# Quantised layers: the rounded values are read as 16-bit integers and split straight into fp16 parts

## The edit

The rounded value's low 16 bits are read as an int16, at a stride of two, in place of subtracting the rounding constant. For each hidden pair VectorE makes the high part of the first block and both low parts, ScalarE the high part of the second; each multiplies by the weight row's scale as it reads. GpSimd's pass over the hidden layer is gone, and so are the clamps of the hidden layer, the input and both weights. The input's high part is a plain fp16 rounding (it was made by adding and taking off a larger constant, in two passes), and the first layer's operands are fp16 where they were bf16.

```diff
@@ -98,6 +98,7 @@
 
         W = sb("weight_slots", [P, SHIFT + E * EW])
         Wh = W[:].bitcast(F16)
+        Wi = W[:].bitcast(I16)
 
         def chunks(ap, c):
             return ap.rearrange("p (c n) -> p c n", c=c)
...
@@ -117,7 +118,7 @@
         at += FC * D
         wout = chunks(W[:, at:at + FC * D], FC)
         at += FC * D
-        win_q = W[:, at:at + DC * FF // 2].bitcast(BF16).rearrange("p (c f) -> p c f", c=DC)
+        win_q = W[:, at:at + DC * FF // 2].bitcast(F16).rearrange("p (c f) -> p c f", c=DC)
         at = raw(2)
         fgate = chunks(W[:, at:at + NX], DC)
         igate = chunks(W[:, at + NX:at + 2 * NX], DC)
@@ -134,6 +135,11 @@
 
             g = raw(5) - FC * TOK + 2 * m * BLK
             return W[:, g:g + 2 * BLK]
+
+        def hid_whole(b, f):
+
+            g = raw(5) - FC * TOK + (b * FC + f) * BLK
+            return Wi[:, 2 * g:2 * g + 2 * BLK].rearrange("p (n w) -> p n w", w=2)[:, :, 0]
 
         def hid_halves(m):
 
@@ -157,7 +163,7 @@
         owner_f = W[0:1, a5:a5 + (JT + 1) * E].rearrange("p (j e) -> p j e", e=E)
         a6 = SHARED_SLOT * EW - NX - ROW
         assert a6 >= a5 + 3 * DC * D
-        xq = W[:, a6:a6 + NX].bitcast(BF16).rearrange("p (h c t) -> p h c t", h=2, c=DC)
+        xq = W[:, a6:a6 + NX].bitcast(F16).rearrange("p (h c t) -> p h c t", h=2, c=DC)
         hT = chunks(W[:, a6:a6 + NX], DC)
         blank = W[:, a6 + NX:a6 + NX + ROW]
 
...
@@ -474,8 +478,6 @@
                 G.tensor_scalar(wout[:, f, :], wout[:, f, :], wstat[:, 6, f:f + 1], ROUND, ALU.mult, ALU.add)\
                     .then_inc(wq_step, 1)
             pool.wait_ge(wq_step, FC)
-            G.tensor_scalar(wout, wout, ROUND + 127.0, ROUND - 128.0, ALU.min, ALU.max).then_inc(wq_step, 1)
-            pool.wait_ge(wq_step, FC + 1)
             G.tensor_scalar(wout_q, wout, -ROUND, 1.0, ALU.add, ALU.mult).then_inc(woutq_ready, 1)
             pool.wait_ge(wtop_part, 1)
             G.partition_all_reduce(wtop[:, 1:2], wtop[:, 0:1], P, ABSMAX).then_inc(wtop_all, 1)
@@ -488,12 +490,6 @@
             pool.wait_ge(hmax_part, 1)
             G.partition_all_reduce(amax[:, 43:44], amax[:, 42:43], P, ABSMAX).then_inc(hmax_all, 1)
 
-
-            pool.wait_ge(wsf_ready, 1)
-            for n in range(NB * FC):
-                pool.wait_ge(hclamp, n // 2 + 1)
-                G.tensor_scalar(hid(*divmod(n, FC)), hid(*divmod(n, FC)), -ROUND, wsf[:, n % FC:n % FC + 1],
-                                ALU.add, ALU.mult).then_inc(hscaled, 1)
 
             full_max(0)
 
@@ -598,16 +594,17 @@
                   scale=gsc[:, f:f + 1]).then_inc(gelu_done, 1)
 
             act.wait_ge(hsc_ready, 1)
-            for m in range(PAIRS_H + 2):
+            for m in range(PAIRS_H + 1):
                 if m < PAIRS_H:
                     A(hid_pair(m), hid_pair(m), ACT.Identity, bias=big[:, 0:1], scale=sc[:, 4:5]).then_inc(hround, 1)
-                if m >= 2:
-
-                    act.wait_ge(hscaled, 2 * (m - 1))
-                    if m >= 4:
-                        act.wait_ge(hq_ready, m - 3)
-                    A(hid_halves(m - 2)[:, :, 0, :], hid_pair(m - 2).rearrange("p (q n) -> p q n", q=2), ACT.Copy)\
-                        .then_inc(hhigh, 1)
+                if m >= 1:
+                    if m == 1:
+                        act.wait_ge(wsf_ready, 1)
+                    act.wait_ge(hround, m)
+                    if m >= 3:
+                        act.wait_ge(hq_ready, m - 2)
+                    b, f = divmod(2 * (m - 1) + 1, FC)
+                    A(hid_halves(m - 1)[:, 1, 0, :], hid_whole(b, f), ACT.Copy, scale=wsf[:, f:f + 1]).then_inc(hhigh, 1)
 
             def gates(n):
                 b, c = divmod(n, DC)
@@ -747,7 +744,6 @@
                 ins = V.tensor_scalar(win_raw[:, f, :], win_raw[:, f, :], wstat[:, 2, f:f + 1], ROUND, ALU.mult,
                                       ALU.add)
             then(ins)
-            then(V.tensor_scalar(win_raw, win_raw, ROUND + 127.0, ROUND - 128.0, ALU.min, ALU.max))
             V.tensor_scalar(win_raw, win_raw, ROUND, None, ALU.subtract).then_inc(winq_ready, 1)
 
             n = 0
@@ -769,9 +765,7 @@
             for b in range(NB):
                 t = slice(b * BLK, (b + 1) * BLK)
                 dve.wait_ge(xround, b + 1)
-                then(V.tensor_scalar(x0[:, :, t], x0[:, :, t], ROUND - 32768.0, ROUND + 32767.0, ALU.max, ALU.min))
-                then(V.tensor_scalar(x0_hi, x0[:, :, t], ROUND, ROUND256, ALU.subtract, ALU.add))
-                then(V.tensor_scalar(xq[:, 0, :, t], x0_hi, ROUND256, None, ALU.subtract))
+                then(V.tensor_scalar(xq[:, 0, :, t], x0[:, :, t], ROUND, None, ALU.subtract))
                 V.scalar_tensor_tensor(xq[:, 1, :, t], x0[:, :, t], ROUND, xq[:, 0, :, t], ALU.subtract,
                                        ALU.subtract).then_inc(xq_ready, 1)
             def maxima(slot, half, down):
@@ -822,15 +816,18 @@
 
             def split_hidden(m):
 
-                if m < PAIRS_H:
-                    dve.wait_ge(hround, m + 1)
-                    V.tensor_scalar(hid_pair(m), hid_pair(m), ROUND + 32767.0, ROUND - 32768.0, ALU.min, ALU.max)\
-                        .then_inc(hclamp, 1)
-                if m >= 2:
-                    dve.wait_ge(hhigh, m - 1)
-                    halves = hid_halves(m - 2)
-                    V.tensor_tensor(halves[:, :, 1, :], hid_pair(m - 2).rearrange("p (q n) -> p q n", q=2),
-                                    halves[:, :, 0, :], ALU.subtract).then_inc(hq_ready, 1)
+                halves = hid_halves(m)
+                b, f = divmod(2 * m, FC)
+                dve.wait_ge(hround, m + 1)
+                V.tensor_scalar(halves[:, 0, 0, :], hid_whole(b, f), wsf[:, f:f + 1], None, ALU.mult)\
+                    .then_inc(hhigh_own, 1)
+                dve.wait_ge(hhigh_own, m + 1)
+                V.scalar_tensor_tensor(halves[:, 0, 1, :], hid_whole(b, f), wsf[:, f:f + 1], halves[:, 0, 0, :],
+                                       ALU.mult, ALU.subtract)
+                dve.wait_ge(hhigh, m + 1)
+                f += 1
+                V.scalar_tensor_tensor(halves[:, 1, 1, :], hid_whole(b, f), wsf[:, f:f + 1], halves[:, 1, 0, :],
+                                       ALU.mult, ALU.subtract).then_inc(hq_ready, 1)
 
             def drain_x1(b):
                 dve.wait_ge(xb_ready, DC)
@@ -882,11 +879,11 @@
                         low_halves(e, e + 1, units[place:place + 1], high=True)
 
             dve.sem_inc(low_done, 2)
-            for m in range(PAIRS_H + 2):
+            dve.wait_ge(wsf_ready, 1)
+            for m in range(PAIRS_H):
                 split_hidden(m)
-                if m >= FC and m % (FC // 2) == 2:
-                    drain_x1(m // (FC // 2) - 2)
-            drain_x1(NB - 2)
+                if m >= 6 and m % (FC // 2) == 2:
+                    drain_x1(m // (FC // 2) - 1)
             drain_x1(NB - 1)
             dve.wait_ge(ld_shared, 16)
             for half in range(2):
```

More of the change, by code:

```diff
@@ L21 @@
 BF16 = mybir.dt.bfloat16
+I16 = mybir.dt.int16
 I32 = mybir.dt.int32
@@ L65 @@
 ROUND = 1.5 * 2.0 ** 23
-ROUND256 = ROUND * 256
 EPS = 1e-8
@@ L217, in adaln_ffn_moe @@
         h = work[:, I:2 * I]
-        x0_hi = chunks(work[:, 0:DC * BLK], DC)
         x1r = chunks(work[:, 0:4 * D], 4)
@@ L273, in adaln_ffn_moe @@
         hround = sem("hround")
-        hclamp = sem("hclamp")
-        hscaled = sem("hscaled")
+        hhigh_own = sem("hhigh_own")
         hhigh = sem("hhigh")
```

## What the kernel has to compute

```python
def quantize_w8_per(w, axis):
    amax = jnp.clip(jnp.max(jnp.abs(w), axis=axis, keepdims=True), 1e-08, None)
    scale = 127.0 / amax
    w_q = jnp.clip(jnp.round(w * scale), -128.0, 127.0) / scale
    ...
def quantize_a16(x):
    amax = jnp.clip(jnp.max(jnp.abs(x)), 1e-08, None)
    scale = 32767.0 / amax
    x_q = jnp.clip(jnp.round(x * scale), -32768.0, 32767.0) / scale
    ...
def _L0_ffn_ref(x, W_in, b_in, W_out, b_out):
    W_in_sim = quantize_w8_per(W_in, axis=0)     # 256 x 1024
    W_out_sim = quantize_w8_per(W_out, axis=1)   # 1024 x 256, one scale for each row
    x_sim = quantize_a16(x)                      # 2048 tokens x 256
    hidden = jax.nn.gelu(x_sim @ W_in_sim + b_in, approximate=False)
    hidden_sim = quantize_a16(hidden)            # 2048 tokens x 1024
    return hidden_sim @ W_out_sim + b_out
...
x = x + _L0_ffn_ref(_L0_cond_ref(x, cond_1024, L0_cond_weight), ...)
x = x + _L1_ffn_ref(_L1_cond_ref(x, ...), ...)
```

## Baseline

| what | us |
|---|---|
| time, median of 3 (range) | 737.85 (736.46 to 740.03) |
| span of the profiled execution | 733.9 |
| first input rounding done, VectorE begins the input split | 30.8 |
| input split done on VectorE, four blocks | 47.4 |
| 32 maxima of the hidden blocks on VectorE | 50.5 to 69.5 |
| 128 products of the first layer on TensorE, 29.2 us in all | 34.7 to 63.9 |
| last GELU done on ScalarE | 64.7 |
| hidden rounding begins on ScalarE | 70.9 |
| last part of the layer's output added on VectorE | 125.3 |
| maxima of the shared expert's weights done on VectorE | 131.7 |
| first gate product of the recurrence on GpSimd | 145.9 |
| scan of the recurrence begins on VectorE | 168.6 |
| busy, whole span: TensorE / VectorE / ScalarE / GpSimd | 619.3 / 541.6 / 403.9 / 261.5 |

### Profiler output for the unedited kernel

How to read it: one execution, slowest core, us unless ns; L and a number is a source line. 1 busy time by engine, 2 the same in 40 slices (tenths; PEclk the granted TensorE clock), 3 DMA queues, 4 the chain that set the end, 5 groups by cost and what they waited for, 6 DMA issues and landing times.

```text
span 733.9 us, 12863 instructions
## 1 busy us (share of the span) xinstructions
PE 619.3 (84%) x3787; PEld 389.4 (53%) x3791; DVE 541.6 (74%) x1050; ACT 403.9 (55%) x593; POOL 261.5 (36%) x270
## 2 busy tenths in 40 slices
PE   5594577992599869878839999999999999999993
PEld 2242123440546546545526666666666666666663
DVE  2899578848889896988827888878798878743331
ACT  2596674441156335455516666666666666666662
POOL 2052895095225740147751312222222222222112
PEclk9898699996599968999969999999999999999999
DMA  8960001310000145112357445222121221212111
GB/s 298 363 234 22 1 0 62 144 43 29 1 0 2 14 142 205 15 52 82 81 195 266 111 120 190 37 29 35 29 36 29 30 35 29 36 29 36 15 14 22
DMA packets 26556, 57.09 MB, mean 78 GB/s; under 512 B 3072, under 2 KB 22784, under 8 KB 25120
## 3 DMA queue, kind: packets, MB, share of 16 engines
q1 hardware_dynamic: 16864, 45.01, 17.3%
q0 software_dynamic: 9664, 11.74, 10.5%
HBM read 37.45 MB, written 19.29 MB: 77 GB/s over the span
## 4 chain that ended last, share of the span: by engine, by line
PE 51%; DVE 22%; POOL 14%; issue 9%; ACT 3%; DMA 1%; POOLq 0%; DVEq 0%; ACTq 0%
PE ps L1290 27%; PE ps L1313 14%; PE ps L1324 5%; POOL weight_slots L495 5%; POOL moved_rows L556 3%; DVE small L807 3%; PE ps L1264 2%; DVE weight_slots L915 2%; DVE work L1068 2%; DVE weight_slots L904 1%; DVE h_T L1091 1%; PE ps L1281 1%; DVE weight_slots L923 1%; POOL weight_slots L512 1%; DVE weight_slots L926 1%
## 5 line engine op out<-in xcount | busy, mean ns | idle before, releaser
L1290 PE MATMUL ps<-weight_slots,xT 128*128 (+1 forms) x1344 | 280.5, 364 | 4.7 <-ACT xT L661 2.4
L528 POOL DMA_INDIRECT out_rows<-yb,idx x56 | 95.0, 1696 | 304.3 <-ACT yb L657 235.1
L1290 PEld LDWEIGHTS ps<-weight_slots,xT 128*128 128x128 f16 x1344 | 131.0, 98 | 134.7 <-issue 3.9
L1313 PE MATMUL ps<-weight_slots,h_T 128*128 (+1 forms) x1176 | 141.9, 277 | 17.0 <-DVE h_T L1094 17.0
L1313 PEld LDWEIGHTS ps<-weight_slots,h_T 128*128 128x128 f16 x1176 | 113.3, 99 | 33.7 <-DVE h_T L1094 12.9
L1068 DVE TENSOR_TENSOR work<-work,ps 128x938 f32<-128x938 f32 x56 | 63.0, 1125 | 61.2 <-PE ps L1290 58.4
L652 ACT ACTIVATE work<-work 128x938 f32<-128x938 f32 x56 | 55.2, 986 | 61.1 <-DVE work L1068 61.1
L1091 DVE TENSOR_TENSOR h_T<-ps,h_T 128x896 f16<-128x896 f32 x56 | 60.8, 1085 | 26.6 <-ACT h_T L665 25.5
L661 ACT ACTIVATE xT<-ps 128x512 f16<-128x512 f16 x57 | 34.0, 597 | 83.3 <-PE ps L1281 83.0
L854 DVE SCALAR_TENSOR_TENSOR weight_slots<-weight_slots,wscale (+2 forms) x63 | 65.2, 1037 | 16.8 <-POOL weight_slots L505 10.1
L665 ACT ACTIVATE h_T<-ps 128x1024 f16<-128x1024 f32 x56 | 57.2, 1022 | 18.9 <-PE ps L1324 18.3
(11 more groups left out here) (197 smaller groups left out, 759.8 us busy)
## 6 DMA issues: line engine op xcount, KB each, us to landing
weight_slots<-in_experts SPq DMA_DIRECT2D x9, 2900.0 KB, 10.2
moved_rows<-weight_slots SPq DMA_DIRECT2D x1, 5330.0 KB, 28.9
xin<-moved_rows SPq DMA_DIRECT2D x41, 130.0 KB, 2.1
weight_slots<-in_x_t SPq DMA_DIRECT2D x4, 512.0 KB, 7.9
out_rows<-work SPq DMA_DIRECT2D x16, 128.0 KB, 1.8
weight_slots<-in_w_in_t SPq DMA_DIRECT2D x1, 1024.0 KB, 10.8
weight_slots<-in_w_out SPq DMA_DIRECT2D x1, 1024.0 KB, 10.5
out_rows<-yb,idx POOLq DMA_INDIRECT x56, 3.9
```

Of the source, the lines that this page charges most:

```text
L528: G.indirect_dma_start(out, bass.IndirectOffsetOnAxis(ap=idx[:, u:u + 1], axis=0), yb[:, u, :], None, compute_op=ALU.add).then_inc(added, 16)
L1290: ins = M(bank(2 * which + b, 0, HALF), xT[:, part, c, :], Wh[:, bass.ds(at + (a + low * I + b * HALF), HALF)], start=(c == 0 and part == ...
L1313: M(bank(6, 0, D), h_T[:, part, c, :], Wh[:, bass.ds(at + (a + low * DU), D)], start=(c == 0 and part == 0 and low == 0), stop=False)
```

## Measured

The kernel now needs 3.5% less time.

The changed kernel took 712.04 us (median of four runs, 710.18 to 714.81) against 737.69 us for the kernel before (median of four, 736.46 to 740.03): a ratio of 0.9645, 95% interval 0.9611 to 0.9678, faster by 25.65 us. Its profiled execution has a span of 711.0 us against 733.9 us.

What follows compares the result with a forecast made beforehand. Between 30.8 and 125.3 us one engine at a time was taken to set the pace, VectorE and then GpSimd. Gains of 6.5, 13 and 5 us made 24.5 us, giving 713.5 us, range 707 to 721.

Steps and rivals of the forecast that it cites:

- Term 1: Input split and hidden maxima: with VectorE freed sooner, hidden rounding starts near 64.3 instead of 70.9 us, gaining 6.5 us.
- Term 2: Hidden split without GpSimd: VectorE sets 2.0 us a pair, the stage falls from 54.4 to 41 us, gaining 13 us.
- Term 3: All-reduce of the weight maximum, now next to the hidden one on GpSimd: its "issue" delay goes, gaining 5 us.
- The rest follows the recurrence and shifts whole: Everything from the recurrence on: moves earlier by the full 24.5 us, with nothing lost.
- The way to a slower kernel: Hidden split: stride-two 16-bit reads slow VectorE's passes to about 1.5 us, kernel 752 us; slower given chance 0.03.

## Afterwards

### Why the prediction was right, and where two errors met

The main cause of the measured 25.65 us is that GpSimd no longer stands in the hidden split. Its 32 scalings had run one behind the other, 2.66 us a pair of blocks; without them pairs follow at 1.85 us on VectorE. With that part of the change alone the kernel took 719.0 us against 739.65, 20.6 us less; with only the changes to the input and the weights it took 732.6, 7.0 us less. And with GpSimd out but VectorE scaling in fp32, without any 16-bit read, it took 714.45 us, so the new number format is a small part. No run took off the clamp of the hidden layer alone, but VectorE, which did it, was not what held that stage: in the kernel before, its low parts waited 15.0 us for ScalarE's high parts, and these 15.7 us for GpSimd's scalings (L495):

```profile
L609 ACT ACTIVATE weight_slots<-weight_slots 128x1024 f16<-128x1024 f32 x16 | 16.8, 1049 | 15.7 <-POOL weight_slots L495 15.7
```

The prediction of 713.5 us lay 1.5 us above the measured 712.04.

**Term 1, the earlier start: right.** The step said that the shorter input split frees VectorE but that the GELUs then hold the hidden maxima, so 6.5 us and not 9. Rounding began at 64.07 us in place of 70.88, 6.8 us earlier, with 0.7 us of maximum behind the last GELU; the changes to the input and the weights alone gave 7.0 us of time. In the five other traces with the same work up to there, rounding began between 63.55 and 65.73 us, so the term is known to about 1 us.

**Term 2, the split's pace: right in mechanism, too small.** It counted 13 us, from an estimate of 0.65 us for each of VectorE's three passes over 512 elements, 2.0 us a pair. The stage shrank by 15.9 us, from 54.4 to 38.5. The two passes with two tensor inputs took 0.75 us (0.66 and 0.75 us on the chain), but the pass with one input took 0.48 us (0.41 on the chain), and pairs came every 1.85 us. The estimate had charged the one-input pass at the rate of a two-input row; the 0.69 us for a one-input pass over 1024 values, known from the input's clamp, was the row to use. The Trainium skill, "VectorE: DVE Perf Modes", section "What auto-detection actually checks", says that an operation whose single source and destination are in SBUF, with outermost dimensions both even or equal, can take a double-rate mode that an operation with two tensor sources does not get. The trace agrees: 480 ns for 512 int16 values at a stride of two, 482 ns for 512 fp32 values in the fp32 variant, 751 ns with two inputs. ScalarE's high part took 0.71 us where the step counted about 0.6; VectorE's low parts waited 0.4 us in all for it.

**Term 3, the all-reduce that no longer waits: right in mechanism, slightly small.** It counted 5 us because the all-reduce of the hidden maximum and that of the shared expert's weights would become neighbours on GpSimd. From the end of the split to the first gate product there are 14.3 us, 20.6 before: 6.3 us. VectorE's maximum ended 6.2 us before the all-reduce began in the kernel before, and 0.2 us before it in the changed one. One idle 128x1 multiplication put between the two all-reduces brought 6.2 us of it back in one trace and 6.8 in another, and made the kernel 5.0 us slower, 717.76 against 712.76 on the same chip. The Trainium skill, "GPSIMD Engine Reference", section "2.1 Instruction dispatch", states a load of about 6 us at the first call of a freshly loaded GpSimd kernel, with no instruction for it in the profile. The idle time here agrees in size; that a load fills it is not shown by any run.

**"The rest follows the recurrence and shifts whole": not borne out, by an amount that stays open.** The three terms measured 6.8 + 15.9 + 6.3 = 29.0 us, and the first gate product was 29.0 us ahead; the kernel gained 25.65 us. In the trace the lead fell to 28.6 us at TensorE's first transposes behind the recurrence, to 27.7 at the first gated product of an expert tile and to 25.7 at the last. But measured a second time, beside each other on one chip, the same two kernels lay 28.3 us apart (712.76 against 741.1, ratio 0.9624, 0.9594 to 0.9654). And the one trace of the kernel before is of a short execution: its span is 733.9 us, while 18 other runs of that kernel, beside the experiments, have spans of 735.5 to 742.3. So between 0.7 and 3.3 us were lost behind the gates, and part of the fall in the trace may lie in that one execution. That the total came within 1.5 us is partly luck: a sum of terms 4.5 us too low and a loss that was not counted nearly cancelled. Against the second measurement the forecast gain of 24.5 us is 3.8 us too small.

Some of the fall in the trace can be named. Ahead of the first tile TensorE worked at half clock in both traces, and in the changed kernel the clock rose later within that tile. The windows (stretch, length, TensorE's busy time (instructions), granted clock, DMA share, GB/s) of the kernel before, whose tile begins at 202.43 us,

```profile
200.00:205.00 5.00, 3.54 (x14) 0.50 0.00 0
205.00:210.00 5.00, 4.31 (x24) 0.98 0.00 0
```

and of the changed kernel, whose tile begins at 173.79 us:

```profile
171.00:176.00 5.00, 3.54 (x15) 0.50 0.00 0
176.00:181.00 5.00, 5.00 (x22) 0.76 0.00 0
```

0.50 is 1.2 GHz, 1.00 is 2.4 GHz. The first 12 products of that tile on the chain took 4.83 us, 3.93 before: 0.9 us. Another 0.87 us is one wait of TensorE for the transposed hidden tile that VectorE makes, at 388.0 us, in the tiles that follow the routing; before, no wait for VectorE stands in the answering stretch. A second trace of the changed kernel has both, 4.66 us for the 12 products and 0.9 us for the wait. The remaining 1.1 us between the first and the last tile stays open; no experiment was made on it.

The profiled spans differ by only 22.9 us because of the last tiles. In the changed kernel the last two groups of 21 products on the chain took 4.15 us (from 693.34) and 3.92 us (from 701.07), with a granted clock of 0.67 from 694 to 704 us; in the trace before they took 2.49 and 2.48 us, at full clock throughout. The first of them stands behind 2.6 us without a product in both traces. The difference is 3.1 us, and 22.9 + 3.1 is 26.0, close to the lead of 25.7 at the last gated product. It is not shown that the change did this: the second trace of the changed kernel has 4.10 and 4.04 us, that with only the input and weights changed 3.96 and 4.11, the fp32 variant 2.49 and 3.87. Only the one trace of the kernel before has both groups fast.

**One reading of the prediction was off.** It said that GpSimd's first scaling began 6.81 us late after the all-reduce ahead of it. That is the whole idle time; the clamped pair that the scaling needed was ready only 1.9 us before it began. No term was built on it.

**The way to a slower kernel did not open.** It supposed 1.5 us for a pass that reads 16-bit words at a stride of two; they took 0.48 and 0.75 us.

### What to carry to other kernels

When work goes off the engine that sets a stage's pace, look for what that engine did next: here about 6 us of 29 came from an all-reduce that no longer changed places with elementwise work on GpSimd. So keep GpSimd's all-reduces together, and read a gap called "issue" ahead of them as a cost of the order of work. Price each pass by a row with the same number of tensor inputs, and check the lead at several later points, against more than one execution of the kernel before, before a gain is called shifted whole.

### What the runs showed of the hardware

GpSimd paid in both directions. From elementwise work to an all-reduce it lost 6.05 to 6.8 us, counted from the end of VectorE's maximum. That time began only when the all-reduce could start: with the idle operation between the two all-reduces, GpSimd had been idle for 38 us when its 6.2 us began. Between two all-reduces in a row there was no such gap, even after 45 us of waiting.

The way back took about 7 us (6.96 us in the changed kernel, 6.89 and 7.21 around the idle operation), and it ran from the end of the all-reduce, whether or not the next operation could start. In the kernel before, the all-reduce of the hidden maximum ended at 70.21 us and the first scaling began at 77.02, 6.81 us later, though the clamped pair it needed came at 75.12:

```profile
74.41 0.71 DVE weight_slots L827
75.12 1.90 issue
77.02 23.95 POOL weight_slots L495 x18
```

In the changed kernel the all-reduce ended at 109.89 us and the first gate product began 6.95 us later, though the reciprocal it needed (L901) came at 113.02:

```profile
109.65 3.36 DVE weight_slots L901
113.02 3.83 issue
116.84 1.26 POOL weight_slots L508
```

So on the way back, unlike ahead of an all-reduce, the wait for an operand and the loss overlapped.

Reading the low half of fp32 words as int16 at a stride of two cost VectorE nothing against fp32: 480 against 482 ns for 512 values. ScalarE's pass over 512 of them took 0.71 us.
